# Graph layer with gathered and counted sums on one core: steps of two gathered groups, one-hots ahead of additions, own rows kept in DRAM

## The edit

A step holds two gathered groups, whose sums lie side by side in one PSUM bank. VectorE's order in a step becomes: finish, counted additions, one-hots of the next step, slot sums, gathered additions. Row slots go from 6 to 7, counted one-hot buffers from 3 to 4. The gathered one-hots are made from f16 operands. In the head GpSimd adds h to x in place; SyncE stores x + h and the transposed h of every block in DRAM, and loads both back for the finish. The finish loses its normalization, transpose, copy and one addition. Counted pieces now run up to the last step but one of the gathered groups.

```diff
-SLOTS = 6
+SLOTS = 7
+GS = 2
-HOTS = 3
+HOTS = 4
+    NSS = -(-NS // GS)
-    D0, D1 = 1, NS - 4
+    D0, D1 = 0, NSS - 2
-        FIN.append(max(READY[i] + 1, FIN[-1] + 2 if FIN else 0))
+        FIN.append(max(READY[i] + 1, FIN[-1] + 1 if FIN else 0))
-        iota_w = sb("iota_w", [P, T * WS])
+        iota_w = sb("iota_w", [P, T * WS], F16)
-        key = sb("key", [P, GD, TPG])
+        key = sb("key", [P, GD, TPG], F16)
@@ SyncE, head: for each block, behind the table's store
+                sp.wait_ge(hT_ok, i + 1)
+                sp.dma_start(own_hT[i, :, :], hT[:, i % UN, :]).then_inc(hT_out[i % UN], 16)
+                if i + 1 in KEPT:        # KEPT = (0, 13, 26, 38, NB)
+                    a = KEPT[KEPT.index(i + 1) - 1]
+                    sp.wait_ge(xh_ok, i + 1)
+                    sp.dma_start(own_x[a * P:(i + 1) * P, :]..., xb[:, a * D:(i + 1) * D]...)
@@ SyncE, finish
-                sp.dma_start(xr[0:n, j % 4, :], x[i * P:i * P + n, :])
+                sp.dma_start(xr[0:n, j % 4, :], own_x[i * P:i * P + n, :])
+                sp.dma_start(hT_own[:, j % 4, :], own_hT[i, :, :])
@@ GpSimd, ahead of the gathers
+            for i in range(NB):
+                pool.wait_ge(h_ok, i + 1)
+                pool.tensor_tensor(xb[:, blk(i)], xb[:, blk(i)], h[:, i % UN, :], ALU.add).then_inc(xh_ok, 1)
@@ TensorE
             for s in range(STEPS):
-                if s < NS:
-                    gathered(s)
-                for j in fin_at(s - 1):
-                    finish(j)
-                for j in fin_at(s):
-                    own_transpose(j)
+                for g in groups(s):
+                    gathered(g)
+                for kind, i in todo[:2]:
+                    piece(kind, i)
+                for j in fin_at(s):
+                    finish(j)
+                for kind, i in todo[2:]:
+                    piece(kind, i)
                 for q in turns_of(s):
                     turn_slots(q)
@@ ScalarE: own_norm(j) and own_copy(j) removed
@@ VectorE: own(j) removed
             for s in range(STEPS):
-                if s + 1 < NS:
-                    hot(s + 1)
-                if s < NS:
-                    add(s)
...
                 for j in fin_at(s - 1):
                     finish(j)
+                for q in adds_of(s):
+                    dense_add(q)
+                for g in groups(s + 1):
+                    hot(g)
+                hots(s + 1)
+                for q in sums_of(s):
+                    dense_sum(q)
+                for g in groups(s):
+                    add(g)
                 for m in splits_at(s):
                     plane_rests(m)
```

More of the change, by code:

```diff
@@ L64, in build @@
     table = nc.dram_tensor("message_table", [N, TD], F32, kind="Internal").ap()
+    own_x = nc.dram_tensor("own_x", [NB * P, D], F32, kind="Internal").ap()
+    own_hT = nc.dram_tensor("own_hT", [NB, D, P], F32, kind="Internal").ap()
     table_rows = table.rearrange("n (t d) -> (n t) d", t=T)
-    D0, D1 = 1, NS - 4
+    NSS = -(-NS // GS)
+    D0, D1 = 0, NSS - 2
     DENSE = [("build", k) for k in range(BG)]
@@ L80, in pieces @@
         return DENSE[n * (s - D0) // m:n * (s - D0 + 1) // m]
-    PROD_STEP = {i: s for s in range(NS) for kind, i in pieces(s) if kind == "prod"}
+    PROD_STEP = {i: s for s in range(NSS) for kind, i in pieces(s) if kind == "prod"}
     LAST = [PROD_STEP[q * MC + MC - 1] for q in range(NQ)]
@@ L87, in done_in @@
         if g < GD:
-            return g
-        return LAST[NQ - BATCHES + (g - GD) // BG] + 3
+            return g // GS
+        return LAST[NQ - BATCHES + (g - GD) // BG] + 2
     READY = [max(done_in(g) for g in range(G) if SLOPE * g - SLACK <= (i + 1) * P - 1) for i in range(NB)]
@@ L99, in build @@
     for s in range(STEPS):
-        if s < NS:
+        for q in range(NQ):
+            if LAST[q] + 2 == s:
+                n += BG
+                ADD_D.append(n)
+        for g in range(s * GS, min(s * GS + GS, NS)):
             n += 1
             ADD_S.append(n)
[L103 to L106, removed]
         THROUGH.append(n)
@@ L112, in turns_of, with adds_of, groups @@
     def turns_of(s):
+        return [q for q in range(NQ) if LAST[q] + 1 == s]
+    def adds_of(s):
         return [q for q in range(NQ) if LAST[q] + 2 == s]
-    def adds_of(s):
-        return [q for q in range(NQ) if LAST[q] + 3 == s]
+    def groups(s):
+        return range(s * GS, min(s * GS + GS, NS))
     def fin_at(s):
@@ L122, in split_step @@
         t, c = divmod(m, MC)
-        return c // 2 if t == 0 else PROD_STEP[(t * BATCHES - 1) * MC + c] + 1
+        return c // 4 if t == 0 else PROD_STEP[(t * BATCHES - 1) * MC + c] + 1
     SPLIT = [split_step(m) for m in range(T * MC)]
@@ L211, in build @@
         st = [work[:, a * MC * D:(a + 1) * MC * D].rearrange("p (h d) -> p h d", h=MC) for a in range(2)]
-        h_own = work[:, 4 * TD + 4 * D:4 * TD + 6 * D].rearrange("p (s d) -> p s d", s=2)
-        hT_own = work[:, 4 * TD + 6 * D:4 * TD + 8 * D].rearrange("p (s d) -> p s d", s=2)
+        hT_own = work[:, 4 * TD + 4 * D:4 * TD + 8 * D].rearrange("p (s d) -> p s d", s=4)
+        fb_h_own = work[:, 0:D]
+        fb_hT_own = work[:, D:2 * D]
         xr = sb("xr", [P, 4, D])
@@ L279, in build @@
         o_st = [sem(f"o_st{i}") for i in range(4)]
[L280 to L283, removed]
+        xh_ok = sem("xh_ok")
+        xh_out = sem("xh_out")
+        hT_out = [sem(f"hT_out{i}") for i in range(UN)]
+        hT_ld = [sem(f"hT_ld{i}") for i in range(4)]
         fin_mm = sem("fin_mm")
@@ L317, in build @@
         CUTS = (0,) + CHUNKS + (NB,)
+        KEPT = (0, 13, 26, 38, NB)
         def blk(i):
@@ L358, in _ @@
                 sp.dma_start(table[i * P:i * P + n, :], msg[0:n, i % UN, :]).then_inc(tab_out[i % UN], 16)
+                sp.wait_ge(hT_ok, i + 1)
[3 more added lines that the diff above has]
+                    sp.wait_ge(xh_ok, i + 1)
+                    sp.dma_start(own_x[a * P:(i + 1) * P, :].rearrange("(b p) d -> p b d", p=P),
+                                 xb[:, a * D:(i + 1) * D].rearrange("p (b d) -> p b d", d=D)).then_inc(xh_out, 16)
+            for s in range(UN):
+                sp.wait_ge(hT_out[s], 16 * len(range(s, NB, UN)))
+            sp.wait_ge(xh_out, 16 * (len(KEPT) - 1))
             for s in range(UN):
@@ L380, in load_x @@
                 n = min(P, N - i * P)
-                sp.dma_start(xr[0:n, j % 4, :], x[i * P:i * P + n, :]).then_inc(x_ld[j % 4], 16)
+                sp.dma_start(xr[0:n, j % 4, :], own_x[i * P:i * P + n, :]).then_inc(x_ld[j % 4], 16)
+                sp.dma_start(hT_own[:, j % 4, :], own_hT[i, :, :]).then_inc(hT_ld[j % 4], 16)
             def store(j):
@@ L530, in gathered @@
                 pe.wait_ge(hot_ok, s + 1)
-                if s >= 1:
+                if s % GS == 0 and s:
                     pe.wait_ge(acc_add, ADD_S[s - 1])
-                to = psS[:, 0:T * WG].rearrange("p (t w) -> p t w", t=T)
+                to = psS[:, s % GS * T * WG:(s % GS + 1) * T * WG].rearrange("p (t w) -> p t w", t=T)
                 for u in range(TPG):
@@ L571, in turn_slots, with finish @@
                              ident[0:BG * WG, 0:BG * WG]).then_inc(d_turn, 1)
-            def own_transpose(j):
-                pe.wait_ge(own_h, j + 1)
+            def finish(j):
+                i = ORDER[j]
+                pe.wait_ge(hT_ld[j % 4], 16 * (j // 4 + 1))
                 if j >= 1:
                     pe.wait_ge(fin_ok, j)
[L577 to L581, removed]
                 pe.wait_ge(acc_add, THROUGH[READY[i]])
                 pe.matmul(psF[:, 0:TD], ones[:, :], bn_3[:, :], start=True, stop=False)
-                pe.matmul(psF[:, 0:TD], hT_own[:, j % 2, :], wnT[:, 0, :], start=False, stop=False)
+                pe.matmul(psF[:, 0:TD], hT_own[:, j % 4, :], wnT[:, 0, :], start=False, stop=False)
                 for t in range(T):
@@ L591, in _, with piece @@
             pe.wait_ge(ctl_ok, 1)
-            for s in range(STEPS):
-                if s < NS:
-                    gathered(s)
-                for j in fin_at(s - 1):
-                    finish(j)
-                for j in fin_at(s):
-                    own_transpose(j)
[L599 to L603, removed]
+            pe.wait_ge(turn_a, SETS.count("A"))
+            pe.wait_ge(turn_d, SETS.count("D"))
+            def piece(kind, i):
+                if kind == "build":
+                    count(i)
+                else:
+                    product(i)
+            for s in range(STEPS):
+                for g in groups(s):
+                    gathered(g)
+                todo = pieces(s)
+                for kind, i in todo[:2]:
+                    piece(kind, i)
+                for j in fin_at(s):
+                    finish(j)
+                for kind, i in todo[2:]:
+                    piece(kind, i)
                 for q in turns_of(s):
                     turn_slots(q)
[L606 to L610, removed]
```

(51 more changed lines are left out.)

## What the kernel has to compute

```python
h = jnp.maximum(_layernorm(x, axis=-1), 0.0)
src_rows = h[src]
parts = [relu(h)]
for t in range(3):
    msg = relu(src_rows @ W_e[t].T + b_e[t])
    msg = jnp.where((edge_type == t)[:, None], msg, 0)
    parts.append(segment_sum(msg, dst, num_segments=6250))
agg = jnp.concatenate(parts, axis=1)
for t in range(3):
    updated = jnp.where((node_type == t)[:, None], agg @ W_n[t].T + b_n[t], updated)
return x + (updated + h)
```

## Baseline

| | |
|---|---|
| median of 3 runs | 1692.43 us (1689.78 to 1692.94) |
| profiled execution | 1690.08 us, span 1687.9 us |
| granted TensorE clock, mean | 0.919 |
| GpSimd's wait for the table's last store ends, first indirect DMA starts | 100.1 us |
| last indirect DMA starts | 1556.0 us |
| starts of the first product (L584) of consecutive blocks at the end | 1570.42, 1577.18, 1583.94, 1590.70 ... 1679.34 us |
| busy: PE, DVE, ACT, POOL | 1460.3, 1014.2, 554.5, 1130.5 us |
| POOL's waits for TensorE (free slots of rows) | 3.0 us in all |
| PE's waits for gathered rows, 300 to 1500 us | 99.1 us in all |

### Profiler output for the unedited kernel

The page is one execution under the profiler, slowest core; times in us unless marked ns, Lnnn a source line. Parts: engine busy times, 40 slices in busy tenths (PEclk is TensorE's granted clock), DMA queues, the critical chain, the costliest instruction groups (busy, mean ns, idle before and its releaser), DMA issues.

```text
span 1687.9 us, 27313 instructions
## 1 busy us (share of the span) xinstructions
PE 1460.3 (87%) x9388; PEld 1155.3 (68%) x9388; DVE 1014.2 (60%) x3408; ACT 554.5 (33%) x1093; POOL 1130.5 (67%) x1100
## 2 busy tenths in 40 slices
PE   6968988989988969989989889889988888898776
PEld 2336877767877748877777777668777777776333
DVE  4668766555756576766666656677656566663211
ACT  7445332322323343333333223443322333231010
POOL 0047777777777787777777777777777777776000
PEclk9777999999999979999999999889999999999777
DMA  6333111111112231111111112221111111111000
GB/s 240 111 97 92 53 54 52 54 52 55 54 55 57 61 107 55 54 52 54 54 52 54 53 51 77 83 71 55 53 52 54 51 53 53 54 56 52 16 21 15
DMA packets 79701, 105.18 MB, mean 62 GB/s; under 512 B 20278, under 2 KB 59349, under 8 KB 79563
## 3 DMA queue, kind: packets, MB, share of 16 engines
q0 software_dynamic: 34688, 71.11, 14.8%
q1 hardware_dynamic: 43997, 31.29, 5.9%
q10 hardware_dynamic: 878, 1.02, 0.2%
HBM read 90.53 MB, written 12.80 MB: 61 GB/s over the span
## 4 chain that ended last, share of the span: by engine, by line
POOL 48%; PE 25%; issue 16%; DVE 6%; ACT 3%; DMA 2%; DVEq 0%; ACTq 0%; POOLq 0%; SPq 0%
POOL rows L431 48%; PE ps L563 6%; PE ps L586 4%; PE ps L549 4%; PE ps L535 3%; PE ps L482 3%; PE ps L584 2%; DVE xr L1032 1%; DVE arena L993 1%; DVE work L1017 1%; ACT mem L731 1%; DMA rows<-message_table,idx 1%; PE ps L480 1%; DMA work<-message_table 1%; DVE mem L1019 1%
## 5 line engine op out<-in xcount | busy, mean ns | idle before, releaser
L431 POOL DMA_INDIRECT rows<-message_table,idx x1084 | 1126.8, 1039 | 425.8 <-issue 327.0
L720 ACT CAST arena<-ps 128x500 f16<-128x500 f32 x792 | 418.2, 579 | 855.3 <-PE ps L549 852.4
L563 PE MATMUL ps<-mem,arena 128*120 128x384 bf16 x3234 | 632.7, 341 | 0.3 <-ACT arena L720 0.3
L563 PEld LDWEIGHTS ps<-mem,arena 128*120 128x120 f16 x3234 | 439.5, 141 | 89.0 <-issue 4.2
L993 DVE TENSOR_SCALAR arena<-iota_j,jkey 128x400 bf16<-128x400 f16 (+2 forms) x1584 | 435.0, 336 | 0.2 <-issue 0.2
L549 PE MATMUL ps<-arena,lhot 128*128 128x200 bf16 (+1 forms) x3168 | 406.3, 281 | 11.9 <-ACT arena L720 10.8
L535 PE MATMUL ps<-onehot,rows 128*128 128x27 f32 x2168 | 286.0, 273 | 144.4 <-DMA rows<-message_table,idx 117.7
L535 PEld LDWEIGHTS ps<-onehot,rows 128*128 128x128 f32 x2168 | 278.0, 198 | 185.1 <-DMA rows<-message_table,idx 153.8
L977 DVE TENSOR_TENSOR acc<-ps,acc 128x20 f32 (+1 forms) x667 | 129.9, 195 | 404.8 <-PE ps L535 352.5
L549 PEld LDWEIGHTS ps<-arena,lhot 128*128 128x128 bf16 x3168 | 324.9, 109 | 53.7 <-issue 16.9
L995 DVE TENSOR_TENSOR lhot<-iota_l,lkey 128x512 bf16<-128x512 f16 x396 | 269.0, 679 | 0.0
(11 more groups left out here) (106 smaller groups left out, 405.3 us busy)
## 6 DMA issues: line engine op xcount, KB each, us to landing
rows<-message_table,idx POOLq DMA_INDIRECT x1084
message_table<-work SPq DMA_DIRECT2D x48, 192.0 KB, 1.8
work<-message_table SPq DMA_DIRECT2D x18, 448.0 KB
xr<-in_x_dram SPq DMA_DIRECT2D x48, 64.0 KB
out_dram<-xr SPq DMA_DIRECT2D x48, 64.0 KB
work<-message_table SPq DMA_DIRECT2D x3, 384.0 KB
arena<-in_L_gnn_W_n_dram ACTq DMA_DIRECT2D x1, 768.0 KB, 8.4
acc<-in_src_dram SPq DMA_DIRECT2D x3, 256.0 KB
```

Source lines behind the costliest of these rows:

```text
L431: pool.indirect_dma_start(out=rows[:, g % SLOTS, u, :], out_offset=None, in_=table_rows, in_offset=bass.IndirectOffsetOnAxis(ap=idx[:, g, ...
L563: m = pe.matmul(psQ[q % 2][0:BG * WG, 0:3 * D], counts[q % 2][:, c * MC + e, :], planes[:, c * MC + e, :, :].rearrange("p v d -> p (v d)") ...
L720: act.copy(counts[q % 2][:, half * HH:(half + 1) * HH, k * WG:(k + 1) * WG], psB[m % 4][:, 0:HH * WG].rearrange("p (h w) -> p h w", w=WG)) ...
```

## Measured

Run time went down by 2.7%.

The changed kernel takes 1644.99 us (median of 10 runs, 1641.41 to 1648.08) against 1692.68 us of the kernel before in the same set of runs (1676.38 to 1701.56): ratio 0.9729, 95% interval 0.970 to 0.9758, some 46 us faster. The profiled execution took 1638.76 us, span 1636.8 us, against a span of 1687.9 us: 51.1 us apart, somewhat more than the medians, as this execution was faster than each of the ten.

The account below looks back on a forecast made before the run. The prediction took GpSimd's 1084 indirect DMAs to bound the kernel from 100 us to 1556 us. It summed 1692.4 - 11 + 4 + 4, about 1689 us, less a little for removed VectorE additions: 1688 us, range 1658 to 1716 us.

Parts of the forecast that it names:

- transpose, copy, handovers: In the chain behind the last gather: removing them saves 0.66 us for each block, 11 us over 17 blocks.
- earlier one-hots: In VectorE's steps during the gathers: save nothing by themselves, since GpSimd waits for nobody while TensorE waits for rows.
- a term that could go either way: In the gathers: about 100 us of excess over 1084 DMAs; shrinking by a quarter gives 1662 us.
- The prediction's mechanism: In the gathers: an indirect DMA takes 0.94 us, but 1.43 us when it begins under VectorE's 0.68 us `lhot`.
- The prediction's fear: In the gathers: each `lhot` in a burst catches a DMA; excess grows by a third, about 35 us, to 1722 us.
- The head: Before the gathers: SyncE issues twice as many stores, delaying GpSimd's start and all gathers by an estimated 4 us.
- The late counted work: At the last gather: counted pieces end one step ahead, so TensorE reaches the last group about 4 us late.

## Looking back

### Why the prediction was right or wrong

Forecast: 1688 us, range 1658 to 1716. Measured: 1644.99 us against 1692.68 us. The direction was right and the size far off.

**Main cause: the TensorE clock at the end.** The prediction took 0.66 us off each of the last 17 blocks (transpose, copy, handovers), 11 us, and left the remaining products at the durations of the kernel before. That is the step that failed. The end, from the last indirect DMA on, went from 131.9 to 90.2 us, 41.7 us less: a block takes 4.43 us instead of 6.81 us. Of these 2.38 us, the pause of TensorE's products between two blocks gives 0.70 us (2.03 to 1.33 us), as forecast, 12 us over 17 blocks; the other 1.68 us, 29 us over 17 blocks, come from the same products at the higher level of the clock (the first two 0.84 instead of 1.58 us, the six behind them 1.94 instead of 2.8 to 2.9 us; mean granted clock 0.99 instead of 0.75). Before the change the clock moved between its two levels in each block; after it, it stays at the high one.

What holds it there is the shorter pause, not a TensorE that is busy with counted work right up to the end. With the own rows alone kept in DRAM in the kernel before, the end took 94.1 us and the clock, low at its start, rose to 1.00; with the counted work alone spread to the end there, the end took 128.6 us and the clock fell from 0.96 back to 0.75. With two unused VectorE operations added to each last block of the changed kernel, the pause rose to 1.85 us, the mean clock fell to 0.78, and the end took 120.4 us; that was one run, and four of its blocks stayed at the high level. The Trainium skill ("TensorE: Matmul & The Clock Gate", What's actually happening) says that "the default state is throttled, and activity releases the throttle". The trace agrees in that the level hangs on what TensorE does from block to block. The busy share of the profile does not tell it, since the same products take longer at the low level: TensorE was busy 86.04 of 117.9 us (73%) at clock 0.75 and 52.81 of 79 us (67%) at 0.99.

**Second cause: the indirect DMAs.** Call "excess" what the 1084 indirect DMAs take beyond 0.944 us each, their median. The prediction said that earlier one-hots save nothing by themselves and left the excess as a term that could go either way, centred on no change. It was no toss-up. Moving VectorE's gathered additions behind the counted one-hots, alone in the kernel before, took the excess from 103.5 to 70.3 us and the kernel to 1660.3 us (ratio 0.9831); putting them back ahead in the changed kernel took the excess from 82.4 to 107.7 us and the kernel to 1662.3 us. In all eight profiled kernels the time from the first to the last indirect DMA less the excess is 1352.4 to 1352.6 us, so the gathers differ by the excess alone.

The prediction's mechanism, a DMA held up when it starts under `lhot`, was right, but the prediction put the whole excess, some 100 us, down to it: of the 103.5 us before, 74.1 belong to DMAs that start under an `lhot`, 15.2 to 21 that start under VectorE's subtraction for the third plane of the table (1.09 us, two inputs). After the change the DMAs under `lhot` cost 46.8 us, with the order alone 34.3 us, with the order put back 77.5 us. The largest part comes from DMAs that start in the first 0.1 us of an `lhot`, 0.48 us each: 110 before, 47 after, 46 with the order alone, 86 with the order put back.

Why the order matters was read from the traces, not isolated by a run. Two things make such a meeting. First, before the change a step's first counted one-hots follow the gathered addition, which waits until the gathered rows have landed and are summed, so their start hangs on when the DMAs ran. The addition's row before, and with the order alone moved:

```profile
L977 DVE TENSOR_TENSOR acc<-ps,acc 128x20 f32 (+1 forms) x667 | 129.9, 195 | 404.8 <-PE ps L535 352.5
...
L977 DVE TENSOR_TENSOR acc<-ps,acc 128x20 f32 (+1 forms) x667 | 128.4, 193 | 152.4 <-PE ps L535 73.9
```

Of the 265 first `lhot` of a step, 70 caught a DMA in their first 0.1 us before, 27 with the order alone moved. Second, a meeting repeats. Timeline of the changed kernel, VectorE and GpSimd, first where the one-hots wait for TensorE, then where they run back to back:

```profile
704.24 0.68 DVE L1001 TENSOR_TENSOR lhot<-iota_l,lkey 128x512 bf16<-128x512 f16 x1
705.03 0.94 POOL L455 DMA_INDIRECT rows<-message_table,idx  x1 [0.30 <-issue]
705.11 1.18 DVE L999 TENSOR_SCALAR arena<-iota_j,jkey 128x400 bf16<-128x400 f16 x4 [0.19 <-PE ps L573]
...
711.71 0.68 DVE L1001 TENSOR_TENSOR lhot<-iota_l,lkey 128x512 bf16<-128x512 f16 x1
711.77 1.43 POOL L455 DMA_INDIRECT rows<-message_table,idx  x1 [0.30 <-issue]
712.31 1.21 DVE L999 TENSOR_SCALAR arena<-iota_j,jkey 128x400 bf16<-128x400 f16 x4
...
713.43 0.68 DVE L1001 TENSOR_TENSOR lhot<-iota_l,lkey 128x512 bf16<-128x512 f16 x1
713.50 1.42 POOL L455 DMA_INDIRECT rows<-message_table,idx  x1 [0.30 <-issue]
```

Back to back, one counted set (`jhot` and `lhot`) comes each 1.72 us, and a held DMA with its issue takes 1.43 + 0.30 = 1.73 us: once they meet, the two run in step, each `lhot` catching the next DMA 0.07 us behind its own start. Before the change, 37 sets followed back to back on one that had caught a DMA so, and 33 of them caught the next. So the step-lock makes 33 of the 110 meetings before, and the first sets of the steps most of the others. The prediction's fear, that longer bursts of one-hots would catch more DMAs, did not come true: of the sets that follow another in a step, 40 of 131 caught a DMA so before, 30 of 262 after.

The Trainium skill ("SBUF — State Buffer", Who interferes with whom) says that a VectorE instruction with two inputs in SBUF contends with a GpSimd instruction that reads SBUF; the `lhot` operation has two such inputs, and this agrees. The gathered one-hot operation of 0.26 us has two such inputs too and cost nothing in 47 starts before the change, which does not. The same section names `tensor_tensor` as an operation that did not stall DMA; here `lhot`, a `tensor_tensor`, does, by 0.48 us in each of the 110 cases before the change.

**The head.** Forecast 4 us later, measured 11.6 us (111.7 and 100.1 us). Over the profiles the first indirect DMA starts at 103.9 to 113.8 us with the stores of the own rows and at 97.1 to 105.9 us without, 9 us apart in the mean. The estimate was made from SyncE's issue alone and left out two things. ScalarE's copies wait for earlier stores of the transposed h to finish, 16.9 us in all, and the chain that ended last holds 14.2 us of these stores. And TensorE's clock was lower, 0.61 instead of 0.80 from 60 to 97 us. With the operations added to the last blocks, where the head is the same program, the clock in that window was 0.93 and the head took 103.9 us; how much of the 11.6 us each of the two makes was not separated.

**The late counted work.** Forecast: TensorE reaches the last group 4 us late, 4 us lost. It comes late as forecast: its products for that group start at 1553.23 us, 6.6 us behind the last DMA's start, where before the change they started 2.6 us behind it. But with the counted work ending two steps earlier the end takes 90.0 us against 90.2 us: nothing is lost, since the first last block then runs at the low clock (6.99 us to the next block instead of 4.43 us).

### What to carry to other kernels

Before summing what a removed step saves on a chain of short matmul bursts, read the granted clock there: half a microsecond of pause per block can decide the level, and that was worth more than the step removed. A mean clock between the two levels says that it moves within the stretch, so compare the same products' durations from block to block. Where GpSimd issues indirect DMAs back to back, look for VectorE operations under which they start, and for what releases those operations: a wait that itself hangs on the DMAs can bring the two together again and again, and two engines with nearly the same period stay together. Moving one short operation was enough here to change this.

### What the runs showed of the hardware

- The clock at the end follows the pause between blocks: 1.33 us in blocks of 4.43 us kept it at 0.99 to 1.00, and raised it there from the low level within three blocks; at 1.85 us its mean was 0.78, at 2.03 us 0.75, moving between 0.50 and 1.00 in most blocks.
- An indirect DMA issued by GpSimd takes 0.944 us, and 1.43 us when it starts just behind the start of a 0.68 us two-input VectorE operation on 16-bit data. Under the gathered one-hot operation of 0.26 us, also with two inputs in SBUF, 47 starts of the kernel before showed no excess, and 53 starts with the order alone moved 3.5 us in all.
- The kernel before spreads over 1676 to 1702 us, the changed one over 1641 to 1648 us.
